# A macaron block of two routed mixtures around attention: the first mixture finishes its rows, the gate products of both mixtures move behind the routing

### Which function is being tuned?

```python
# B, T, D = 4, 1024, 256; E = 8 experts, hidden 512; 16 heads
x = x + 0.5 * ffn(layernorm(x))
x = x + attention(layernorm(x))          # causal, dense projections
x = x + 0.5 * ffn(layernorm(x))          # the same weights as the first
# ffn: each token goes to one expert
logits = tokens @ Wr + br
probs = softmax(logits); expert = argmax(probs); max_prob = probs[expert]
h = relu(tokens @ W1[expert] + b1[expert])
out = (h @ W2[expert] + b2[expert]) * max_prob
```

### What does the change do?

The first mixture now does as the second: it gathers xn and x together from one array of double rows, multiplies by the gate, adds x and scatters finished rows; the projection loads them into x. For this the routing stage of the first mixture stores x. In both mixtures the mask products of the gate move into the experts stage, the masks of the slots lie in the space of x, ScalarE makes one of them instead of GpSimd, and the first gather is issued inside the routing stage. The gathers have eight buffers in both.

```diff
+MARKS = 3
+GATHERS_IN_ROUTE = 1
+X_RING = 8
+
+
+def marks_in_x(k):
+
+    def half(n):
+        first = (n + 2) * SEQ_BLOCKS
+        return k.x[:, first:first + SEQ_BLOCKS, :].rearrange("p j d -> p (j d)").bitcast(BF16)
+
+    return (half(0)[:, 0:BLOCKS * P].rearrange("p (i r) -> p i r", r=P),
+            half(1)[:, 0:BLOCKS * MARKS * SLOT_BLOCKS].rearrange("p (i m s) -> p i m s", m=MARKS, s=SLOT_BLOCKS))
+
+
+def gather_buffers(k):
+
+    return [k.x[:, 2 * u:2 * u + 2, :].rearrange("p a d -> p (a d)") for u in range(X_RING)]
+
+
+def gather(nc, k, j, u):
+
+    nc.gpsimd.indirect_dma_start(
+        out=gather_buffers(k)[u], out_offset=None, in_=k.both_tok,
+        in_offset=bass.IndirectOffsetOnAxis(ap=k.slot_token[:, j:j + 1], axis=0)).then_inc(k.slot_x_in[u], 16)
...
-        at_row = sb("at_row", [P, BLOCKS, P], BF16)
-
-        MARKS = 3
         past = sb("past", [P, SLOT_BLOCKS, E])
-        if first:
-            at_block = sb("at_block", [P, BLOCKS, MARKS, SLOT_BLOCKS], BF16)
-        else:
-            at_block, at_gate = (
-                xn_all[:, u * SEQ_BLOCKS:(u + 1) * SEQ_BLOCKS, :].rearrange("p j d -> p (j d)").bitcast(BF16)
-                [:, 0:BLOCKS * MARKS * SLOT_BLOCKS].rearrange("p (i m s) -> p i m s", m=MARKS, s=SLOT_BLOCKS)
-                for u in range(XN_RING))
+        at_row, at_block = marks_in_x(k)
...
+                sp.wait_ge(k.x_rest_in, 16)
+                for b in (2, 3, 0, 1):
+                    store_x(sp, k, b)
             else:
                 load_rest(0)
+                store_x(sp, k, B - 1)
                 for b in range(B):
                     store(b)
                     for e in range(b + 1, E if b == B - 1 else b + 2):
                         load_rest(e)
-                store_x(sp, k, B - 1)
                 sp.wait_ge(rest_in, 16 * 2 * E)
-                sp.wait_ge(k.x_stored, 16 * B)
+            sp.wait_ge(k.x_stored, 16 * B * (layer + 1))
...
+            act.wait_ge(marked, 1)
+            nc.scalar.mul(at_block[:, :, 2, :], at_block[:, :, 0, :], k.partition[:]).then_inc(by_partition, 1)
...
-            if not first:
-                ordered(nc.vector.tensor_copy(gate_part[0][:], k.gate[:]))
-                ordered(nc.vector.tensor_tensor(gate_left[:], k.gate[:], gate_part[0][:], ALU.subtract))
-                ordered(nc.vector.tensor_copy(gate_part[1][:], gate_left[:]))
-                ordered(nc.vector.tensor_tensor(gate_part[2][:], gate_left[:], gate_part[1][:], ALU.subtract))
...
+            dve.wait_ge(k.x_stored, 16 * B * (layer + 1))
...
-            if not first:
-                for n in range(3):
-                    nc.vector.tensor_tensor(at_gate[:, :, n, :], at_block[:, :, 0, :],
-                                            gate_part[n][:].unsqueeze(2).broadcast_to([P, BLOCKS, SLOT_BLOCKS]),
-                                            ALU.mult)
...
+            nc.vector.tensor_copy(k.slot_token, slot_f[:]).then_inc(k.token_made, 1)
...
-            if not first:
-                ordered(nc.vector.tensor_copy(k.slot_gate[:], slots_ps[:, 3, :]))
-                for n in (4, 5):
-                    ordered(nc.vector.tensor_tensor(k.slot_gate[:], k.slot_gate[:], slots_ps[:, n, :], ALU.add))
...
-            pool.wait_ge(marked, 1)
-            nc.gpsimd.tensor_tensor(at_block[:, :, 2, :], at_block[:, :, 0, :],
-                                    k.partition[:].unsqueeze(2).broadcast_to([P, BLOCKS, SLOT_BLOCKS]),
-                                    ALU.mult).then_inc(by_partition, 1)
+            for u in range(XN_RING):
+                pool.wait_ge(xn_out[u], 16 * (B // XN_RING) * HALVES)
+            pool.wait_ge(k.x_stored, 16 * B * (layer + 1))
+            pool.wait_ge(k.token_made, layer + 1)
+            for j in range(GATHERS_IN_ROUTE):
+                gather(nc, k, j, j)
...
-                if not first:
-                    last = nc.tensor.matmul(slots_ps[:, MARKS:, :], at_row[:, j, :], at_gate[:, j, :, :],
-                                            start=False, stop=(j == BLOCKS - 1), skip_group_check=True)
...
-        RING = 2 * AHEAD if last_stage else AHEAD
-        if last_stage:
-            x_rows = [k.x[:, 2 * u:2 * u + 2, :].rearrange("p a d -> p (a d)") for u in range(RING)]
-        else:
-            x_rows = [sb(f"x_rows{u}", [P, D]) for u in range(RING)]
+        RING = X_RING
+        x_rows = gather_buffers(k)
...
-                    pool.wait_ge(y_copied if last_stage else x_turned, j - (RING - 1))
+                    pool.wait_ge(y_copied, j - (RING - 1))
                     pool.sem_inc(k.passed, 1)
-                nc.gpsimd.indirect_dma_start(
-                    out=x_rows[u][:, :], out_offset=None, in_=k.both_tok if last_stage else k.xn_tok,
-                    in_offset=bass.IndirectOffsetOnAxis(ap=k.slot_token[:, j:j + 1], axis=0)).then_inc(x_in[u], 16)
+                gather(nc, k, j, u)
...
+                nc.gpsimd.indirect_dma_start(
+                    out=k.out_tok if last_stage else k.x1_tok, out_offset=where, in_=y_rows[u][:], in_offset=None,
+                    bounds_check=N_TOK - 1, oob_is_err=False).then_inc(y_out[u], 16)
+
+            for j in range(GATHERS_IN_ROUTE, RING):
...
-                if not last_stage:
-                    if not isinstance(j, int) or j >= Y_RING:
-                        dve.wait_ge(y_out[n % Y_RING], 16 * times)
-                    nc.vector.tensor_tensor(y_rows[n % Y_RING][:], y_ps[u][:], bias, ALU.add).then_inc(y_copied, 1)
-                    return
...
+            def split_gate():
+                nc.vector.tensor_copy(gate_part[0][:], k.gate[:]).then_inc(gate_split, 1)
+                dve.wait_ge(gate_split, 5 * layer + 1)
+                nc.vector.tensor_tensor(gate_left[:], k.gate[:], gate_part[0][:], ALU.subtract).then_inc(gate_split, 1)
+                dve.wait_ge(gate_split, 5 * layer + 2)
+                nc.vector.tensor_copy(gate_part[1][:], gate_left[:]).then_inc(gate_split, 1)
+                dve.wait_ge(gate_split, 5 * layer + 3)
+                nc.vector.tensor_tensor(gate_part[2][:], gate_left[:], gate_part[1][:],
+                                        ALU.subtract).then_inc(gate_split, 1)
+                dve.wait_ge(gate_split, 5 * layer + 4)
+
+            def mark_gate(n):
+                nc.vector.tensor_tensor(at_gate[:, :, n, :], at_block[:, :, 0, :],
+                                        gate_part[n][:].unsqueeze(2).broadcast_to([P, BLOCKS, SLOT_BLOCKS]),
+                                        ALU.mult).then_inc(gate_marked, 1)
+
             find_expert(0, 0)
-            for j in range(2):
-                rest_of_x(j, j)
+            split_gate()
+            mark_gate(0)
+            rest_of_x(0, 0)
+            mark_gate(1)
+            mark_gate(2)
+            rest_of_x(1, 1)
             FIRST = Y_RING + 1
-            for j in range(FIRST):
+            activate(0, 0)
+            dve.wait_ge(gate_summed, layer + 1)
+            nc.vector.reduce_sum(k.slot_gate[:], gate_ps[:].rearrange("p n s -> p s n"), AX_X).then_inc(
+                gate_split, 1)
+            dve.wait_ge(gate_split, 5 * layer + 5)
+            for j in range(1, FIRST):
                 activate(j, j % STEP)
...
+            pe.wait_ge(gate_marked, MARKS * (layer + 1))
+            for j in range(BLOCKS):
+                last = nc.tensor.matmul(gate_ps[:], at_row[:, j, :], at_gate[:, j, :, :],
+                                        start=(j == 0), stop=(j == BLOCKS - 1))
+            last.then_inc(gate_summed, 1)
...
-            def load_y(b):
-                if not isinstance(b, int) or b:
-
-                    sp.wait_ge(dve_step, (b - 1) * LN_STEPS + (SEQ_BLOCKS + 1))
-                sp.dma_start(y[:], k.y_rows[bass.ds(b * SEQ_BLOCKS, SEQ_BLOCKS), :, :]
-                             .rearrange("i p d -> p i d")).then_inc(y_in, 16)
+            def load_x1(b):
+                rows = slice(b * SEQ_BLOCKS, (b + 1) * SEQ_BLOCKS)
+                sp.dma_start(k.x[:, rows, :], k.x1_rows[rows, :, :].rearrange("i p d -> p i d")).then_inc(x1_in[b], 16)
...
-            def add_blocks(b, blocks):
+            def measure_blocks(b, blocks):
 
                 if blocks[0] == 0:
-                    dve.wait_ge(y_in, 16 * (b + 1))
-                for j in blocks:
-                    nc.vector.scalar_tensor_tensor(
-                        row(b, j), y[:, j, :],
-                        k.gate[:, bass.ds(b * SEQ_BLOCKS + j, 1)], row(b, j), ALU.mult, ALU.add).then_inc(dve_step, 1)
-                dve.wait_ge(dve_step, b * LN_STEPS + (blocks[-1] + 2))
-                dve.sem_inc(k.passed, 1)
+                    dve.wait_ge(x1_in[b], X1_IN[b])
...
                 for j in blocks:
                     last = nc.vector.bn_stats(stats[:, j, :], row(b, j))
```

(71 more changed lines are left out.)

### What does the profiler show before the change?

One profiled execution on the slowest core, in us unless ns is written; L12 is line 12 of the kernel. 1 busy time (PEld: TensorE's weight loads), 2 busy tenths in 40 slices (PEclk: granted clock), 3 DMA queues, 4 the chain that ended last, 5 costly groups with the idle time before them and its releaser, 6 DMA issues. The chain is left out here.

```text
span 1121.0 us, 21574 instructions
## 1 busy us (share of the span) xinstructions
PE 943.2 (84%) x6191; PEld 570.3 (51%) x6192; DVE 837.4 (75%) x2179; ACT 565.3 (50%) x992; POOL 367.1 (33%) x529
## 2 busy tenths in 40 slices
PE   4516999955889699999999999999999872699995
PEld 2305888944765333334433344334433431599995
DVE  6894677746999498887788778887885187588885
ACT  3522444423663356665666566665667631144442
POOL 1753455522442112222222112222122201355552
PEclk9657999986999899999999999999999986799998
DMA  9726522213796855554254256544110077333330
GB/s 301 227 73 227 221 72 73 75 41 110 254 284 240 227 88 77 77 77 77 39 113 75 44 76 115 77 77 61 23 54 21 1 229 259 114 106 112 104 103 18
DMA packets 86260, 130.02 MB, mean 116 GB/s; under 512 B 11254, under 2 KB 53272, under 8 KB 85913
## 3 DMA queue, kind: packets, MB, share of 16 engines
q1 hardware_dynamic: 76466, 104.29, 37.2%
q0 software_dynamic: 8736, 24.66, 7.0%
q10 hardware_dynamic: 976, 0.05, 0.1%
HBM read 77.24 MB, written 52.17 MB: 115 GB/s over the span
## 5 line engine op out<-in xcount | busy, mean ns | idle before, releaser
L1618 ACT ACTIVATE p_v<-s_ps 128x1024 f32<-128x1024 f32 (+3 forms) x384 | 300.7, 815 | 154.9 <-PE s_ps L1765 152.4
L996 DVE TENSOR_REDUCE top_scores<-side 128x1 f32<-128x512 f32 (+2 forms) x330 | 211.1, 682 | 49.8 <-PE side L986 28.4
L981 PE MATMUL side<-k,q 96*128 96x512 bf16 (+2 forms) x720 | 208.1, 332 | 2.7 <-DVE top_scores L996 1.0
L1765 PE MATMUL s_ps<-q,k 99*128 99x512 bf16 (+3 forms) x768 | 189.5, 329 | 9.9 <-DMA q<-slot_both 5.0
L1662 DVE CUSTOM_DVE_ANT_0 side<-side,wide_mask 128x384 f32<-128x384 f32 (+1 forms) x240 | 145.2, 645 | 28.9 <-PE side L981 28.8
L1748 PE MATMUL sum_ps<-p_v,v 128*32 128x512 f32 (+3 forms) x1536 | 165.0, 501 | 2.0 <-POOL p_v L1573 1.9
L1573 POOL TENSOR_SCALAR_AFFINE_SELECT p_v<-p_v 128x256 f32<-128x256 f32 x256 | 102.5, 406 | 178.6 <-ACT p_v L1618 177.5
L981 PEld LDWEIGHTS side<-k,q 96*128 96x128 bf16 x720 | 62.1, 97 | 159.1 <-issue 81.5
L733 ACT CAST h_high<-h_cols 128x256 fp32r<-128x256 f32 x156 | 63.5, 407 | 128.6 <-DVE h_cols L799 120.7
L799 DVE TENSOR_SCALAR h_cols<-h_cols_ps,b_t 128x128 f32<-128x128 f32 x312 | 87.9, 344 | 34.6 <-PE h_cols_ps L868 34.6
L1765 PEld LDWEIGHTS s_ps<-q,k 99*128 99x128 bf16 x768 | 71.9, 99 | 70.3 <-ACT p_v L1618 21.0
(11 more groups left out here) (226 smaller groups left out, 1711.4 us busy)
## 6 DMA issues: line engine op xcount, KB each, us to landing
q<-q_parts SPq DMA_DIRECT2D x96, 128.0 KB, 4.7
k<-k_parts SPq DMA_DIRECT2D x96, 128.0 KB, 7.6
raw<-in_L_ffn_W_dram SPq DMA_DIRECT2D x32, 256.0 KB, 3.0
w_rest_saved<-w_rest SPq DMA_DIRECT2D x16, 512.0 KB, 13.0
v_rows<-p_v SPq DMA_DIRECT2D x16, 512.0 KB, 8.2
v<-v_rows SPq DMA_DIRECT2D x16, 512.0 KB, 8.6
w_rest<-w_rest_saved SPq DMA_DIRECT2D x16, 512.0 KB, 5.7
q_parts<-p_parts SPq DMA_DIRECT2D x8, 768.0 KB, 3.5
```

The lines of the kernel that those rows point to most:

```text
L981: last = nc.tensor.matmul(bank[:, m * keys:(m + 1) * keys], q[0:LANES, hd, i * P:(i + 1) * P], kk[0:LANES, hd, h * HALF:h * HALF + keys], ...
L996: return nc.vector.reduce_max(k.top[:, h, hd:hd + len(pieces), i], bank[:, 0:len(pieces) * keys].rearrange("q (m n) -> q m n", n=keys), AX_X)
L1618: nc.scalar.activation(probs[t % 2][:, p, :, 0:n], s_ps[p][:, :, 0:n], ACT.Exp).then_inc(probs_made[p], 1)
L1765: last = nc.tensor.matmul(s_ps[p][:, a, 0:n], kk[G % GROUPS][:, p * 2 + a, j * P:(j + 1) * P], q[G % GROUPS][:, p * 2 + a, first:first + n ...
```

### How fast was the old version?

| what | value |
|---|---|
| time, median of 3 runs | 1128.61 us (1123.86 to 1131.8) |
| profiled execution: time, span | 1122.7 us, 1121.0 us |
| busy: PE, DVE, ACT, POOL | 84%, 75%, 50%, 33% of the span |
| first gather and last scatter of the first mixture issued | 88.42 us, 241.23 us |
| projection: the normalisations of two sequences begin | 292.40 us, 315.77 us |
| projection: PE busy in the slices from 280 to 336 us | 8 tenths |
| HBM traffic in the first three slices of 28 us | 301, 227, 73 GB/s |

### What did the forecast say?

Stages end in barriers, so only the engine last in its stage counts. Savings of 14 and 11 us minus costs of 6, 2.5 and 0.5 us gave 16 us less, 1113 us, 8 times in 10 between 1103 and 1123 us.

### Faster or slower?

Faster: a run takes 1.2% less time than it did.

The changed kernel takes 1113.12 us (median of 4 runs, 1112.22 to 1117.81), the kernel before 1128.57 us (1123.86 to 1131.8). The ratio is 0.9882, with a 95% interval from 0.9847 to 0.9918: 13.3 us less by the ratio, between 9 and 17 us. The profiled execution took 1112.6 us, its span is 1110.7 us, 10.3 us less than before.

What follows compares the result with a forecast made beforehand.

Steps and rivals of the forecast that it cites:

- projection: Projection stage: x + gate*y leaves VectorE, TensorE becomes the limit; 11.5 us from three sequences plus 2.5 us at the start, 14 less.
- second routing, to the first x_high: Second routing stage: gate masks, splitting, copying and part of TensorE's products go, first gather comes earlier; together 11 us less.
- both experts stages (gate products, finishing): Experts stages: 32 gate products each on TensorE, 6 us in all; VectorE's finishing operation adds 0.5 us in the first.
- first routing, to the first x_high: First routing stage: stores of x cost 6 us, row masks return 2 us, early gather 1.5 us; 2.5 us lost.
- The early gather: End of both routing stages: the first gather, issued before the barrier, gives 1.5 us in each layer.
- the masks, the splitting and the copies: Second routing stage: three gate masks (6.27 us), gate splitting (0.9 us) and copying (0.6 us) leave.
- TensorE's lag behind the last mask: Second routing stage: about 2 us of TensorE's 64 products behind the last mask go.
- the wait for the stores of x: First routing stage: x must be stored (4 MB) before the marks overwrite it, landing near 81 us, 6 us later.
- The gate products: Each experts stage: 32 gate products on TensorE, priced from 8 in 0.97 us, cost about 3 us a layer.
- VectorE's extra operation per block: First experts stage: VectorE's finishing operation hides behind TensorE, costing 0.5 us at the stage's end.
- the slower ending: x stores at half rate (+14 us), VectorE delaying 39 first-experts blocks (+16 us): about 1142 us; chance of slower 0.05.

### Why was the prediction right in its time, and where a step of it was wrong?

The forecast was 16 us less, 1113 us, between 1103 and 1123 us; measured were 1113.12 us. The main cause of the gain is the one named: the projection was set by VectorE, and x + gate*y, which the first mixture's scatter now carries, left it. With that operation's cost put back on VectorE, and nothing else of the old order, the kernel took 1124.6 us, 11.5 us more than the changed 1113.1 us, and a sequence of the projection 23.1 instead of 19.6 us. But the agreement to 0.1 us is luck: single terms were off by up to 4 us, some against each other, the two profiled executions differ by 10.3 us, and by the ratio the runs differ by 13.3 us, not 16. In the table, x_high is ScalarE's first work in an experts stage.

| step of the prediction | forecast | profiled executions |
|---|---|---|
| projection | -14 | -13.3 |
| second routing, to the first x_high | -11 | -8.0 |
| both experts stages (gate products, finishing) | +6.5 | +4.2 |
| first routing, to the first x_high | +2.5 | +3.0 |
| attention, untouched | 0 | +3.8 |
| sum | -16 | -10.3 |

- **The projection** (it makes q, k and v, one sequence after the other; VectorE's 7.5 us a sequence go, TensorE becomes the limit, so 4 us a sequence come back): right. The sequence went from 23.4 to 19.6 us with TensorE busy 19.0 us of it. The pairs of the combination took 1.8 to 2.4 us beside GpSimd's subtractions; the changed kernel has neither the operations nor that delay. By the Trainium skill, page "SBUF — State Buffer", section "SBUF: two separate sides", VectorE and GpSimd share a port pair as an exclusive lock, and a VectorE operation with two SBUF inputs takes it against a GpSimd operation that reads SBUF. The trace of before agrees: two such operations took 0.88 us while GpSimd was idle, 2.42 us beside it.
- **The early gather** (issued before the barrier, it gives 1.5 us a layer): this is the step that failed. With this gather in flight the barrier opened 4.6 to 5.1 us after VectorE's last operation, against 0.9 and 1.1 us with the gather moved behind it; that it waits until the gather has landed is inferred from these times. The first x_high came 0.7 and 0.4 us later than with the late gather. The long barrier also held back the following gathers, and with them the load of b2, the bias of the second product, for which VectorE waited 1.94 us in the first mixture of the changed kernel; that experts stage took 151.2 us up to its last scatter, 149.1 us with the late gather. So 3 us of expected gain became 1 us of loss at the first x_high, and 3.6 us of loss by the spans of the two profiles. With the late gather the median was 1111.7 us, 1.5 us below the changed kernel, and at like granted clocks its runs were 3 to 5 us shorter.
- **The second routing** otherwise: the masks, the splitting and the copies came out as forecast (6.2, 0.9 and 0.7 us of shift in the timelines). TensorE's lag behind the last mask was forecast at 2 us and was 0.7 us: VectorE waited 0.71 us for the last product before, and not at all after. With the second layer's gate products put back in its routing, the span was 5.8 us longer (1112.9 against 1107.1 us, both with the first gather behind the barrier).
- **The first routing**: the wait for the stores of x was forecast at 6 us and was 3.9 us. The rate assumed, 300 GB/s, was not what missed: from the first store's issue at 64.9 us to VectorE's start at 79.0 us the 4 MB took 14.1 us, which is that rate, though the profile shows 347 to 379 GB/s between 68 and 78 us. The forecast's landing near 81 us held some 2 us more than 4 MB at its own rate, with no row behind them. The 2 us paid for the missing early gather, so the stage's sum came out right, +3.0 for +2.5 us, by two wrong terms.
- **The gate products** (32 more on TensorE at the start of each experts stage): forecast 3 us a layer, measured 1.9 us, and the experts stages 1.8 and 2.5 us longer. The row that priced them, 8 products in 0.97 us, gives 3.9 us for 32, not 3. It stands in a stretch with the granted clock at 0.50; over them in the experts stages the clock was 0.97 and 0.94 in the mean, and so the price was half. The first mixture's 1.8 us are not simply these products: with the late gather the stage took 149.1 us from the first x_high to its last scatter, as long as before the change, so the wait for b2 made it longer, and something not forecast hid the products. Before, TensorE waited 2.2 us for gathered rows between 105 and 125 us, with four gather buffers; with eight it does not wait for them. No run tries the buffers apart. VectorE's extra operation per block hid behind TensorE in all 39 blocks of the first mixture, so the slower ending (0.4 us a block, and stores of x at half the rate) did not come.
- **Attention**: nothing changed there and nothing was forecast, but the profiled execution lost 2.9 us when the granted clock fell to 0.50 after a wait of TensorE that in the profile of before left it at 1.00. From attention's first output rows to the moments of the second mixture's second sequence it took 496.6 us in the profile of before, 496.6 and 497.1 us with the combination's cost back and with the gate products back in the routing, and 499.9, 500.0 and 500.1 us in the changed kernel and the two kernels with the late gather. The program there is the same in all six, and the kernel with the gate products back in the second routing differs from the changed kernel only behind this place, so the change does not by itself bring these 3 us. How often the clock falls there in the runs of either kernel is not shown. Without them the two profiles differ by 13.2 us, near the ratio's 13.3 us; each is one execution, so the agreement is worth little.

The direction and the range were right because the two large gains rest on durations of operations that were on the path. By the ratio the gain is 13 us, 3 us less than forecast; the early gather is the largest miss, 4 us short at the first x_high and 6.6 us short by the spans, and the cheaper gate products and the shorter wait for the stores of x made up part of it.

### What carries over to other kernels?

Before moving work off an engine, take the busy time of the next engine in the same stretch as the bound: the projection gave back 3.8 us a sequence for 7.5 us of work removed, because TensorE stood at 20 of 23.4 us. Price an operation from a row at the granted clock that it will meet: the gate products took half of what their row said. A transfer issued just ahead of a stage's barrier can be what the barrier then waits for; compare the wait at the barrier in both traces before counting its latency as saved, and look at what is triggered by the transfers queued behind it. And compare events stage by stage before believing a total: a forecast can be right to 0.1 us with terms wrong by up to 4 us. Look at the granted clock of each run before comparing medians of a few runs: here two groups of runs of one kernel stand 7 us apart with it.

### What did the runs show of the hardware?

- A stage's barrier with a gather of GpSimd in flight opened 4.6 to 5.1 us after VectorE's last operation, in all five cases seen over three kernels; with no gather in flight it opened after 0.9 to 1.1 us, in three cases over two kernels. That it waits for the landing is inferred from the times: three of the five gathers have their landing in a trace, 3.4 or 3.5 us after issue, and the barrier opened 0.7 to 1.0 us behind it.
- The same wait of TensorE, about 2.5 us, was followed by a granted clock of 1.00 in three profiles and of 0.50 in three others, at a cost of 2.9 to 3.5 us. By the Trainium skill, page "TensorE: Matmul & The Clock Gate", Part 1, the clock gate has only these two levels, 1.2 and 2.4 GHz, and the number of matmuls that one kernel runs at the lower one at its start differs from run to run. The two levels agree with these profiles (0.50 and 1.00 of full speed), and the difference between executions shows here in the middle of a kernel as well.
- Three masks of VectorE (128 x 1248 in bfloat16) took 6.27 us with a GpSimd mask beside them and 4.19 us without; four row masks 6.70 and 4.62 us.
- The runs of one kernel spread over 2.5 to 9.5 us, and the longer ones tend to have the lower mean granted clock: with the first gather behind the barrier 1105.5 to 1109.0 us at 0.925 to 0.929, 1114.3 to 1115.0 us at 0.916 to 0.918.
